# Rows of x asked for earlier, Wb kept as bf16 in DRAM, the output bias split in the first stage, and earlier sums in the attention

**Profile.** The page is one execution under the profiler, slowest core; times in us unless marked ns, Lnnn a source line. Parts: engine busy times, 40 slices in busy tenths (PEclk is TensorE's granted clock), DMA queues, the critical chain, the costliest instruction groups (busy, mean ns, idle before and its releaser), DMA issues. The chain is left out here.

```text
span 2916.9 us, 36056 instructions; the slowest of 8 cores (2901.2 to 2916.9 us)
## 1 busy us (share of the span) xinstructions
PE 2481.7 (85%) x11664; PEld 1117.5 (38%) x11664; DVE 1145.9 (39%) x1477; ACT 815.9 (28%) x1380; POOL 715.1 (25%) x519
## 2 busy tenths in 40 slices
PE   5999999989999999999556665479999597999994
PEld 2444344424444444443233333134444243444441
DVE  1002100058888888887545544011211221121132
ACT  0010000017777777777333333000000100000011
POOL 1232333350000000000242333243222133322233
PEclk9999999979999999999788788699999798999997
DMA  9866866641101000000443444995444889644487
GB/s 281 237 151 180 254 199 190 209 105 28 28 28 28 28 6 6 7 8 5 146 173 148 162 175 185 308 308 169 142 151 151 275 285 305 195 146 150 150 267 269
DMA packets 183380, 454.84 MB, mean 156 GB/s; under 512 B 11793, under 2 KB 20129, under 8 KB 170017
## 3 DMA queue, kind: packets, MB, share of 16 engines
q1 hardware_dynamic: 177010, 407.97, 44.2%
q10 hardware_dynamic: 6192, 44.57, 4.3%
HBM read 376.46 MB, written 67.63 MB: 152 GB/s over the span
## 5 line engine op out<-in xcount | busy, mean ns | idle before, releaser
L29 PE MATMUL pf<-wbf,x2T 128*128 128x512 bf16 x4096 | 940.5, 387 | 130.9 <-POOL wbf L882 126.8
L29 PEld LDWEIGHTS pf<-wbf,x2T 128*128 128x128 bf16 x4096 | 403.7, 99 | 647.0 <-issue 188.8
L460 DVE TENSOR_REDUCE racc<-sS 128x1 f32<-128x1024 f32 x512 | 611.7, 1222 | 69.7 <-PE sS L29 59.6
L504 ACT ACTIVATE probs<-rb 128x512 bf16<-128x512 f32 x1024 | 547.1, 599 | 165.1 <-PE rb L29 164.3
L882 POOL CAST wbf<-wst 128x1024 bf16<-128x1024 f32 x320 | 338.7, 1063 | 718.3 <-PE pf L29 483.3
L946 DVE TENSOR_TENSOR r<-pf,r 128x512 bf16<-128x512 f32 x128 | 86.0, 672 | 853.7 <-PE pf L29 850.2
L29 PE MATMUL pp<-OT,w_bf 128*128 128x512 bf16 x1536 | 361.5, 388 | 45.6 <-DVE w_bf L199 39.3
L29 PE MATMUL rb<-qe,kTa 128*128 128x512 bf16 x1024 | 320.4, 379 | 47.4 <-ACT probs L504 46.0
L29 PE MATMUL sS<-kTa,qm 128*128 128x512 bf16 x1024 | 312.2, 388 | 21.5 <-DVE racc L460 13.9
L29 PE MATMUL a<-probs,V 128*128 128x512 bf16 x1024 | 288.6, 379 | 0.2 <-ACT probs L504 0.2
L139 POOL CAST OT<-xstg 128x2048 bf16<-128x2048 f32 x96 | 181.7, 1893 | 411.4 <-PE pp L29 252.7
(11 more groups left out here) (67 smaller groups left out, 1079.0 us busy)
## 6 DMA issues: line engine op xcount, KB each, us to landing
wst<-wbT SPq DMA_DIRECT2D x320, 512.0 KB, 4.8
xstg<-xrot SPq DMA_DIRECT2D x96, 1024.0 KB, 7.3
xt<-xrow SPq DMA_DIRECT2D x16, 2048.0 KB, 11.7
out<-ost ACTq DMA_DIRECT2D x32, 1024.0 KB, 11.6
x2T_d<-x2t SPq DMA_DIRECT2D x16, 1024.0 KB, 3.9
x2r_d<-xr SPq DMA_DIRECT2D x16, 1024.0 KB, 6.8
x2T<-x2T_d SPq DMA_DIRECT2D x32, 512.0 KB, 10.3
V<-wkT SPq DMA_DIRECT2D x8, 1024.0 KB, 19.6
```

The lines of the kernel that those rows point to most:

```text
L29: return pe.matmul(o, l, r, start=st, stop=sp, skip_group_check=True)
L460: dve.reduce_max(racc[:, (q % 2) * 8 + c:(q % 2) * 8 + c + 1], S[i % 2][:], AX.X, negate=True).then_inc(s_sr, 1)
L504: act.activation(probs[s % 7][:, k * WE:k * WE + WE], R[(s * WE2 + k) % NE][:], AF.Exp).then_inc(s_exp, 1)
```

**Starting point.**

| what | before |
|---|---|
| time, 3 runs | median 2940.74 us, 2918.84 to 3056.15 |
| profiled execution | 2918.52 us; span of its slowest core 2916.9 us |
| first stage, attention | to about 625 us, to about 1395 us |
| output stage, last stage | to about 1825 us, to the end |
| TensorE busy | 2481.7 us (85%) |
| VectorE, ScalarE, GpSimd busy | 1145.9, 815.9, 715.1 us |
| TensorE idle ahead of the products with Wb | 130.9 us |
| VectorE idle ahead of adding x (output stage) | 162.9 us, of which 145.7 for rows of x |
| HBM read, written | 376.46 MB, 67.63 MB |

**Computes.**

```python
def attention(x):                        # x: [4, 4096, 4096]
    q, k, v = heads(x @ Wqk.T + bqk, x @ Wv.T + bv)      # 8 heads of 64
    a = softmax(q @ k.T) / sqrt(512)
    return (a @ v) @ Wo.T + bo           # Wo: [4096, 512]

def ffn(x):                              # no activation: one wide product, plus 8 experts of rank 16
    p = softmax(x @ W_router.T); keep the two best, renormalised -> combine
    h = (x @ A[e].T) * combine[e]
    return x @ W_base.T + b_base + 2.0 * sum_e(h @ B[e].T)   # W_base: [4096, 4096]

x = layernorm(x + attention(x))
x = layernorm(x + ffn(x))
```

**Modification.**

- Output stage: the load of tile t + 3's rows of x is issued before the stores of older tiles, which follow it by two more turns of the loop; xn has three buffers; transposes and the products with the ranks come one odd piece later, and the gates move with them.
- The output bias is split into two bf16 parts in the first stage and written to DRAM; the output stage reads it from there.
- Wb is read once, in the attention, cast by GpSimd and written to DRAM as bf16; Wo comes in the same row of loads, in halves. The last stage reads bf16 Wb straight into a ring of seven buffers of 2048 columns; its other loads move to other places.
- Attention: a unit's sums are read out in step 1 and divided in step 2 of the next unit (2 and 3 before); the ring of probs has 6 buffers (7 before), and the products with V lag less.

```diff
 WE = 512
-SUM_AT, DIV_AT = 2, 3
...
 
                 def load_wv(dc):
+                    if dc == 0:
+                        sp.wait_ge(s_bo, 3)
+                        sp.wait_ge(d_bo, 48)
                     wait_pos(sp, s_wc, 16 + dc - 1)
                     sp.dma_start(wstg[dc % 2][:], w_r[2][:, dc, :]).then_inc(d_wv.sem(dc), 16)
...
+                    if n == 8:
+                        sp.dma_start(bvb[:], K["c_bvB"].ap()).then_inc(d_b, 16)
+                        sp.dma_start(bof, K["c_bo"].ap()).then_inc(d_bo, 16)
+                    if n == 16:
+                        for i in range(2):
+                            sp.wait_ge(s_bo, 1 + 2 * i)
+                            sp.dma_start(K["bo_d"].ap()[i, :, :], bo2[i]).then_inc(d_bo, 16)
...
                     dve.tensor_copy(dst[:, g * 2048:g * 2048 + 2048], vstg[w % 6]).then_inc(s_wc, 1)
+                dve.wait_ge(d_bo, 16)
+                dve.tensor_copy(bo2[0], bof).then_inc(s_bo, 1)
+                dve.wait_ge(s_bo, 1)
+                dve.tensor_tensor(bof, bof, bo2[0], ALU.subtract).then_inc(s_bo, 1)
+                dve.wait_ge(s_bo, 2)
+                dve.tensor_copy(bo2[1], bof).then_inc(s_bo, 1)
...
 
-        return max(2, (10 - kp + 1) // 2 if kp < 6 else 0)
+        return max(2, (9 - kp) // 2 if kp < 4 else 0)
...
         sb = lambda n, sh, dt: st.enter_context(nc.sbuf_tensor(n, sh, dt))
-        wstgo = sb("wstgo0", [128, 1024], F32)
-        probs = [sb("probs%d" % i, [128, 1024], BF16) for i in range(7)]
+        wf = [sb("wf%d" % i, [128, 512], F32) for i in range(2)]
+        wb = [sb("wb%d" % i, [128, 1024], BF16) for i in range(2)]
+        probs = [sb("probs%d" % i, [128, 1024], BF16) for i in range(6)]
...
+
+                def load_wf(n):
+
+                    wait_pos(sp, s_wc, n - 1)
+                    if n < 32:
+                        src = K["woT"].ap()[(n // 8) * 128:(n // 8) * 128 + 128,
+                                            (n % 8) * 512:(n % 8) * 512 + 512]
+                    else:
+                        c, dc = (n - 32) // 32, n % 32
+                        src = K["wbT"].ap()[dc * 128:dc * 128 + 128, c * 512:c * 512 + 512]
+                    sp.dma_start(wf[n % 2][:], src).then_inc(d_wf.sem(n), 16)
+
+                def store_wb(m):
+
+                    sp.wait_ge(s_wc, 32 + 2 * m + 2)
+                    sp.dma_start(K["wbb_d"].ap()[m // 16, :, (m % 16) * 1024:(m % 16) * 1024 + 1024],
+                                 wb[m % 2][:]).then_inc(d_wb.sem(m), 16)
 
...
-                        hh, c = u // 4, u % 4
-                        wait_pos(sp, s_wo, u)
-                        sp.dma_start(wstgo[:], K["woT"].ap()[c * 128:(c + 1) * 128,
-                                                            hh * 1024:(hh + 1) * 1024]
-                                     ).then_inc(d_wo, 16)
+                    for n in range(9 * u, 9 * u + 9):
+                        load_wf(n)
+                        if n >= 35 and n % 2:
+                            store_wb((n - 35) // 2)
+                store_wb(127)
+                for m in (126, 127):
+                    d_wb.wait(sp, m)
 
             @blk.gpsimd
...
-                                     wstgo[:]).then_inc(s_wo, 1)
+                for n in range(32):
+                    d_wf.wait(pool, n)
+                    pool.tensor_copy(wo_bf[:, n * 512:n * 512 + 512], wf[n % 2][:]).then_inc(s_wc, 1)
+                for n in range(32, 288):
+                    m = (n - 32) // 2
+                    d_wf.wait(pool, n)
+                    if n % 2 == 0:
+                        d_wb.wait(pool, m - 2)
+                    pool.tensor_copy(wb[m % 2][:, (n % 2) * 512:(n % 2) * 512 + 512], wf[n % 2][:]
+                                     ).then_inc(s_wc, 1)
 
             @blk.tensor
             def _(pe):
...
                         v0 = kc * 768 + (h // 2) * 192 + (h % 2) * 64
                         t = mm(pe, A[u % NA][:], V[:, v0:v0 + 128],
-                               probs[s % 7][:, k * 512:k * 512 + 512], kc == 0, kc == 31)
+                               probs[s % 6][:, k * 512:k * 512 + 512], kc == 0, kc == 31)
                     t.then_inc(s_av, 1)
 
...
-                            wait_pos(act, s_av, s - 6)
-                        act.activation(probs[s % 7][:, k * WE:k * WE + WE], R[(s * WE2 + k) % NE][:],
+                            wait_pos(act, s_av, s - 5)
+                        act.activation(probs[s % 6][:, k * WE:k * WE + WE], R[(s * WE2 + k) % NE][:],
                                        AF.Exp).then_inc(s_exp, 1)
                     if s % 16 == SUM_AT and s >= 16:
...
         ar_bf = sb("ar_bf", [128, 32 * 136], BF16)
         xt = [sb("xt%d" % i, [128, D], F32) for i in range(3)]
-        xn = [sb("xn%d" % i, [128, D], BF16) for i in range(2)]
+        xn = [sb("xn%d" % i, [128, D], BF16) for i in range(3)]
         xr = [sb("xr%d" % i, [128, D], BF16) for i in range(2)]
         x2t = [sb("x2t%d" % i, [128, D], BF16) for i in range(2)]
...
                                      ).then_inc(d_x.sem(t), 16)
 
-                sp.dma_start(bof, K["c_bo"].ap()).then_inc(d_c, 16)
                 load_x(0)
+                sp.wait_ge(s_z, 1)
+                sp.dma_start(bo2[0:2, :].rearrange("i (p n) -> i p n", n=128), K["bo_d"].ap()
+                             ).then_inc(d_bo, 16)
+                load_x(1)
                 for n in range(4):
                     wait_pos(sp, s_arc, n - 1)
                     sp.dma_start(chunks(arst[n % 2], 8), ar_r[:, 8 * n:8 * n + 8, :]
                                  ).then_inc(d_ar.sem(n), 16)
-                sp.wait_ge(s_bo, 3)
-                sp.dma_start(bo2[1:2, :], bolo).then_inc(d_bo, 16)
-                load_x(1)
-                sp.wait_ge(d_bo, 16)
                 load_x(2)
                 sp.dma_start(bBb[:], K["c_bB"].ap()).then_inc(d_c, 16)
-                for t in range(NT):
-                    sp.wait_ge(s_te, 4 * t + 4)
-                    sp.dma_start(x2T_d.ap()[t, :, :], x2t[t % 2][:]).then_inc(d_xt.sem(t), 16)
-                    sp.wait_ge(s_xr, 4 * t + 4)
-                    sp.dma_start(x2r_d.ap()[t, :, :], xr[t % 2][:]).then_inc(d_xr.sem(t), 16)
-                    load_x(t + 3)
+                for i in range(NT + 2):
+                    load_x(i + 3)
+                    if i >= 2:
+                        t = i - 2
+                        sp.wait_ge(s_xr, 4 * t + 4)
+                        sp.dma_start(x2r_d.ap()[t, :, :], xr[t % 2][:]).then_inc(d_xr.sem(t), 16)
+                        sp.wait_ge(s_te, 4 * t + 4)
+                        sp.dma_start(x2T_d.ap()[t, :, :], x2t[t % 2][:]).then_inc(d_xt.sem(t), 16)
                 sp.wait_ge(s_he, NT)
                 sp.dma_start(K["hs_d"].ap(), hsT[:]).then_inc(d_hs, 16)
...
                     for j in range(8):
                         i = pe.transpose(ptr[n % 2][:, j * 128:j * 128 + 128],
-                                         xn[t % 2][:, (8 * q + j) * 128:(8 * q + j) * 128 + 128],
+                                         xn[t % 3][:, (8 * q + j) * 128:(8 * q + j) * 128 + 128],
                                          id16[:])
                     i.then_inc(s_tr, 1)
...
+                    if t >= 5:
+                        turn_hs(t - 5)
                     for c in range(8):
                         if t < NT:
                             piece(t, c)
-                        if 2 <= t < NT + 2 and c % 2:
-                            turn(t - 2, c // 2)
-                            if c > 1:
-                                ranks(t - 2, c // 2 - 1)
-                    if 2 <= t < NT + 2:
-                        ranks(t - 2, 3)
+                        k = 4 * t + c // 2 - 9
+                        if c % 2 and 0 <= k < 4 * NT:
+                            turn(k // 4, k % 4)
+                        if c % 2 and 0 <= k - 1 < 4 * NT:
+                            ranks((k - 1) // 4, (k - 1) % 4)
 
             @blk.vector
             def _(dve):
                 dve.memset(bo2[:], 0.0).then_inc(s_z, 1)
...
+                            gate_a(t - 3)
                     if t < NT:
                         mean_var(t)
-                    if 2 <= t < NT + 2:
-                        gate_a(t - 2)
-                    if t >= 4:
-                        keep_hs(t - 4)
 
             @blk.scalar
...
+                for t in range(NT + 3):
+                    for k in range(4 * t - 9, 4 * t - 5):
+                        if 0 <= k < 4 * NT:
+                            copy_out(k)
+                        if k == 4 * t - 7 and t >= 3:
+                            gate_exp(t - 3)
                     if t < NT:
                         normalise(t)
-                    if t >= 2:
-                        gate_exp(t - 2)
 
...
-    load_at = {(0, 12): 2, (1, 12): 3, (8, 6): 4, (9, 6): 5, (10, 6): 6, (11, 6): 7}
-    wb_r = dram_chunks(K["wbT"])
-    NR = 12
```

(117 more changed lines are left out.)

**Estimate beforehand.** TensorE was taken to set the time, standing still in the output and last stages; 2918.52 us less 115, less 100, plus 5 gave about 2710 us, with 2665 to 2785 as the range.

**After the run.** Faster: a run takes 8.3% less time than it did.

The kernel became faster: 2695.87 and 2672.7 us in the undisturbed executions, against 2918.84 to 2940.74 us before, a ratio of 0.9169 with a 95% interval of 0.9042 to 0.9296. The median of all executions after, 2793.97 us, holds some in which one die or both ran at a lower clock, and is not compared. The forecast was 2710 us, within 2665 to 2785.

The account below looks back on a forecast made before the run.

Parts of the forecast that it names:

- The output stage would lose 110 to 120 us, entered as 115: Output stage: x rows asked ahead and bias from DRAM give about 310 us where 430 passed, 110 to 120 less.
- The last stage would gain 100 of the 126.8 us: Last stage: Wb at half the bytes without a cast saves 100 of the 126.8 us TensorE waits for GpSimd's casts.
- The attention would carry the loads and casts of Wb: Attention: nine loads and casts a unit, 1.9 us each, take 17 us of about 24, so they fit.
- The earlier sums would move the attention by 5 us at most: Attention: earlier sums and the shorter ring of probs move it by 5 us at most, entered as plus 5.
- The first stage was left out of the sum: First stage: the sum held no term for it, only for the output stage, last stage and attention.
- The road to a slower kernel: Attention: serial loads, casts, stores, 33 us a unit, delay q, adding some 300 us; kernel about 3000 us; slower 0.03.

**Why the prediction was right.**

The forecast was 2710 us for a kernel that took 2695.87 and 2672.7 us. The main cause of the 247 us (2916.9 less 2669.7 on core 7) is the output stage, and in it the place of one load in the queue: the rows of x of the tile three ahead stood behind stores whose data was not ready, and the queue stood there for 361.1 us in all. With that order alone changed, and the rest of the stage as before, the stage went from 433.3 to 331.2 us, 102 us. The second is the number of bytes of Wb in the last stage, 86 us on core 7 and 95 by the medians of the eight cores.

- **The output stage would lose 110 to 120 us, entered as 115, for want of the late rows of x and the bias: right in mechanism, mis-sized.** It lost 140.5 us on core 7 (436.4 to 295.9) and 136 by the medians. VectorE's wait for rows of x went from 145.7 to 1.3 us, TensorE's wait behind it from 99.9 to 2.1, and the wait for the bias from 22.1 to 7.9. Of the 25 us that the forecast missed on core 7, 14 lie in the stage after the change, put at 310 us: TensorE was busy 14.0 us a tile where 14.5 had been taken from one row at a clock of 0.84, and stood still a little less than was allowed. Another 6 lie in its start, read as 430 us from stretches of 40 us, and 5 in entering 115. The granted clock rose from 0.79 to 0.88 as the stops went, and TensorE's busy time fell by 26.5 us.
- **The last stage would gain 100 of the 126.8 us for which TensorE waited for the casts: right in mechanism.** The stage gained 86.4 us on core 7 and 95 by the medians, but not as forecast: the wait fell by 77 us only, to 49.8, the waits for other loads and for VectorE grew by 8, and 21 us came as less busy time at a higher granted clock (0.93 to 0.97), for which the forecast had no term. That the size came out so near is in part luck. What the forecast named as the remaining limit, the crowding of x2T, x2r and stores, is there: 36.3 of the 49.8 us lie in the first 110 us of the stage, where 40 us have a DMA share of 0.99. That the bytes and not the cast set the time was shown from both sides: float32 Wb with no cast brought the wait back to 125.8 us, while bf16 Wb with a copy by GpSimd in the old place left it at 63.0 us and the stage 7 us longer. The prediction spoke of a wait for GpSimd's casts, as the trace names it; that is only the last link, since the casts had themselves waited 235.0 us for their loads.
- **The attention would carry the loads and casts of Wb: right.** They were put at 17 us of a unit's 24, and nine casts took 17 us, with loads that land in 3.4 us and two buffers. With the old place of the sums, the attention with all of this took 754.8 us against 754.3 before.
- **The earlier sums would move the attention by 5 us at most: wrong.** Summed in as 5 us more, the attention became 12.9 us shorter. TensorE stood still 7.6 us less, of which 7.0 are its wait for the exponentials (46.0 to 39.0 us), and was busy 5.3 us less (695.2 to 689.8) at a granted clock of 1.00 in both, for which no row gives a reason. Putting the sums, lags and ring back returned the attention to 754.8 us. This term was argued from the small edit and not from a row.
- **The first stage was left out of the sum: right.** It ended 7.4 us earlier on core 7, but that is the scatter of one core: before, the cores ended it at 633.4 to 645.2 us, core 7 last, and the medians are 635.5 and 634.4 us.
- **The road to a slower kernel, loads of weights that hold back those of q until the attention grows by 300 us: not taken.** Each pair would have had to go one after the other, at 33 us a unit; two buffers overlapped them.

So the total was nearly right by errors that offset in part. On core 7 they are 25 us too little in the output stage and 18 in the attention, against 14 too much in the last stage, and 7 in the first; by the medians 21 and 17 too little, against 5 too much, and 1.

**What to carry to other kernels.**

Follow a wait back past the engine that the row names: both large waits here were of loads, one behind stores in program order and one short of bandwidth, though VectorE and GpSimd were named. When a queue issues in program order, put the load whose condition is met early ahead of the store whose condition is met late. Where a stage has steps in which the DMA share is at 1 while another stage hardly uses it (0.06 over the attention before, 0.49 after, on core 7), moving the conversion there can cost almost nothing, here 0.5 to 1.7 us, and halves the bytes where they hurt. Look at more than one core before a stage's gain is given to the microsecond: the same change is 86 us of the last stage on one core and 95 by the medians.

**What the runs showed of the hardware.**

- A bf16 operand read at every second place, as the upper halves of float32 words, slows a steady stream of products by about 4%: 179 in place of 187 instructions in 40 us, at a granted clock of 1.00 in both, and also 187 where the same float32 loads ran beside it. The Trainium skill's page "SBUF — State Buffer" says, in the note on cachelines under "Door 1: The DMA port swizzle", that consecutive reads within a 16-byte line go at full rate and that bf16 can be strided up to 8 places for free. This trace differs for TensorE's moving operand, and the measurement decides.
- A cast by GpSimd from float32 to bf16 and a copy from bf16 to bf16 took the same 1040 ns for 128x1024; half the width took 613 ns, so two small casts cost 186 ns more than one.
- In the last stage, on core 7 before and after, a DMA share of 0.99 to 1.01 over 40 us goes with 311 to 338 GB/s while all eight cores run. The Trainium skill's page "DMA: Bandwidth & Descriptors", under "Specifications", gives about 358 GB/s as a core's part of the HBM; these stretches stay 6 to 13% below it, and single slices of 1.25 us lie on both sides of it (190 to 439 GB/s from 2115 to 2165 us).
- On core 7, 47 of the 227 us that the two stages gave are busy time that fell with no instruction less, as the granted clock rose. In the last stage, before and after, stretches of 40 us in which TensorE did not stop were granted 1.00 (187 products of 512 columns, which is 2.4 GHz); of those with stops that are shown, the one with 38.25 us busy was granted 1.00 too, the others 0.68 with 19.24 us, 0.84 with 28.02, 0.96 with 32.52, and 0.87 with 33.36, which followed directly on the one with 0.96.
